# Weighting and summing the expert outputs of a decoder layer on VectorE

## The diff under test

The weighted product and the sum become one VectorE operation per 128 tokens, `res[2] = Y * weight + res`, read from the bank itself. ScalarE's `expert_out` and GpSimd's `expert_add` go, and with them the `ye` buffers. TensorE's next expert now waits for `ysum`, VectorE's semaphore. VectorE does the sum of expert u/2 - 2 ahead of its own work for each even unit u from 4 on, and the last two sums ahead of the third statistics.

```diff
@@ TensorE, down
                 elif u % FC == 0:
-                    reach(pe, "ye_r", m, u // FC)
+                    reach(pe, "ysum", m, u // FC)
...
@@ ScalarE
-            def expert_out(m, e):
-                reach(act, "w2d", m, FC * e + FC)
-                reach(act, "yadd", m, e - 1)
-                if e == 0:
-                    reach(act, "lgv", m, 13)
-                for t in range(NT):
-                    i = act.mul(ye[:, e % 2, t * D:(t + 1) * D], Y[:, t * D:(t + 1) * D], lg[:, 5, t, e:e + 1])
-                i.then_inc(done["ye_r"], 1)
...
                 act.activation(mt_u[:, u % 2, :], M[2 * u % 3][:, :], ACT.Tanh).then_inc(done["tanh_m"], 1)
-                if u >= 3 and u % 2 == 1:
-                    expert_out(m, u // 2 - 1)
...
@@ VectorE
+            def expert_sum(m, e):
+
+                reach(dve, "w2d", m, FC * e + FC)
+                if e == 0:
+                    reach(dve, "lgv", m, 13)
+                    if isinstance(m, int):
+                        dve.wait_ge(stored, 16 * m)
+                    else:
+                        dve.wait_ge(ld_tok, 16 * (m + 2))
+                reach(dve, "ysum", m, e)
+                for t in range(NT):
+                    i = dve.scalar_tensor_tensor(res[2][:, t, :], Y[:, t * D:(t + 1) * D], lg[:, 5, t, e:e + 1],
+                                                 res[1 if e == 0 else 2][:, t, :], ALU.mult, ALU.add)
+                i.then_inc(done["ysum"], 1)
+
             def unit(m, u):
                 a, k = M[2 * u % 3], M[(2 * u + 1) % 3]
+                if u >= 4 and u % 2 == 0:
+                    expert_sum(m, u // 2 - 2)
                 reach(dve, "tanh_m", m, u + 1)
...
             def statistics(k, b):
                 if k == 2:
-                    reach(dve, "yadd", b, E)
+                    expert_sum(b, E - 2)
+                    expert_sum(b, E - 1)
+                    reach(dve, "ysum", b, E)
...
@@ GpSimd
-            def expert_add(m, e):
-
-                reach(pool, "yadd", m, e)
-                reach(pool, "ye_r", m, e + 1)
...
-                pool.tensor_tensor(res[2][:, :, :], ye[:, e % 2, :].rearrange("p (t d) -> p t d", t=NT),
-                                   res[1 if e == 0 else 2][:, :, :], ALU.add).then_inc(done["yadd"], 1)
...
-                units(m, AT_SCORE)
-                if m is not None:
-                    experts_end(m)
+                if m is not None:
+                    deviation(2, m)
```

More of the change, by code:

```diff
@@ L156, in decoder_kernel @@
         stage = sb("stage", [P, 8, L])
-        mt_u, mt_h, ye = stage[:, 0:2, :], stage[:, 2:5, :], stage[:, 5:7, :]
+        mt_u, mt_h = stage[:, 0:2, :], stage[:, 2:5, :]
         win = gz[:, :, :].rearrange("p h l -> p (h l)")[:, 0:642]
@@ L204, in decoder_kernel @@
             raw_c=3, tap0=3, tanh_c=3, tanh_z=2, ecs_r=2, dd_r=8, dec=2, xtok_r=2, x1h=1, q32_r=4, mt_r=1,
-            prob=HA, x2h=1, x2c_r=1, lexp=1, tanh_m=U, ye_r=E,
+            prob=HA, x2h=1, x2c_r=1, lexp=1, tanh_m=U,
             conv=9, xs_r=3, gz_r=2, bw_r=6, m_r=2, s_r=6, y1_r=2,
@@ L209, in decoder_kernel @@
             norm0=4, norm1=4, norm2=4, x1l=1, qh_r=2, qc_r=2, qst_r=4, tmax=16, msplit=3,
-            att_r=2, rs_r=2, x2l=1, lgv=13, topv=8, moe_u=U, moe_h=U,
+            att_r=2, rs_r=2, x2l=1, lgv=13, topv=8, moe_u=U, moe_h=U, ysum=E,
             scb_r=1, copies=8, mask_r=2, csd_r=2, yg_r=2, bo_r=1, eps0=1, eps1=1, eps2=1, rstd0=1, rstd1=1, rstd2=1,
-            yadd=E,
         )
@@ L676, in units @@
                         unit(m, u)
-            def experts_end(m):
-                expert_out(m, E - 1)
             def columns(m):
@@ L819, in _ @@
                 unit(NB - 1, u)
-            experts_end(NB - 1)
         @block.vector
@@ L1268, in front @@
                     pool.tensor_tensor(ecs[:, h, :], clow[:, :], ecs[:, h, :], ALU.mult).then_inc(done["csd_r"], 1)
-                units(m, AT_COLUMNS)
                 if m is not None:
                     static_copies(b)
-                units(m, AT_GATE)
                 deviation(0, b)
@@ L1275, in front @@
                     static_copies(b)
-                units(m, AT_NORM)
                 reach(pool, "norm0", b, NT)
@@ L1294, in _ @@
             deviation(1, NB - 1)
-            for u in range(U):
-                unit(NB - 1, u)
-            experts_end(NB - 1)
+            deviation(2, NB - 1)
 def kernel(**inputs):
```

## The program it belongs to

```python
probs = jax.nn.softmax(logits.astype(jnp.float32), axis=-1)
top_w, top_e = jax.lax.top_k(probs, TOP_K)
...
top_w = (top_w / norm).astype(x.dtype)
c = jnp.sum(jax.nn.one_hot(top_e, NUM_EXPERTS, dtype=x.dtype) * top_w[..., None], axis=1)
out = jnp.zeros_like(xf)
for e in range(NUM_EXPERTS):
    h = jax.nn.silu(xf @ w1[e].T) * (xf @ v1[e].T)
    out = out + h @ w2[e] * c[:, e:e + 1]
...
x = _layernorm(x + _L0_ffn_ref(x, L0_ffn_router_w, L0_ffn_w1, L0_ffn_v1, L0_ffn_w2), axis=-1)
```

## Where the time went without the edit

| | before |
|---|---|
| time, median of 3 runs | 442.1 us (439.47 to 444.87) |
| time of the profiled execution | 444.76 us |
| its span | 443.0 us |
| TensorE matmul busy | 359.8 us (81%) |
| VectorE busy | 288.1 us (65%) |
| ScalarE busy | 200.7 us (45%) |
| GpSimd busy | 103.3 us (23%) |
| VectorE in 40 slices of the span, tenths | 1681579519888883298697952887889642656552 |
| ScalarE products (line 663), 128 of 128x128 | 36.5 us |
| GpSimd adds (line 1228), 32 of 128x512 | 40.8 us |
| chain that ended last | PE 48%, DVE 29%, issue 9%, ACT 6%, POOL 4% |

### Its profile

How to read it: one execution, slowest core, us unless ns; L and a number is a source line. 1 busy time by engine, 2 the same in 40 slices (tenths; PEclk the granted TensorE clock), 3 DMA queues, 4 the chain that set the end, 5 groups by cost and what they waited for, 6 DMA issues and landing times.

```text
span 443.0 us, 6397 instructions
## 1 busy us (share of the span) xinstructions
PE 359.8 (81%) x1984; PEld 271.0 (61%) x1984; DVE 288.1 (65%) x654; ACT 200.7 (45%) x467; POOL 103.3 (23%) x124
## 2 busy tenths in 40 slices
PE   3927953899598999994998999968999999399981
PEld 2826832335487778543887777346877773178871
DVE  1681579519888883298697952887889642656552
ACT  4516450377414537675126355771154564024451
POOL 5004044001603212316003213143041212102223
PEclk9999967599799999997699999995999999759997
DMA  8600000000000000010000000100000000000000
GB/s 269 285 12 3 0 24 0 0 1 12 2 1 1 1 1 1 0 59 0 0 0 0 0 0 0 47 12 0 0 0 0 0 0 24 0 2 0 2 0 24
DMA packets 3880, 8.69 MB, mean 20 GB/s; under 512 B 715, under 2 KB 1432, under 8 KB 3480
## 3 DMA queue, kind: packets, MB, share of 16 engines
q1 hardware_dynamic: 3864, 8.49, 5.5%
HBM read 6.92 MB, written 1.05 MB: 18 GB/s over the span
## 4 chain that ended last, share of the span: by engine, by line
PE 48%; DVE 29%; issue 9%; ACT 6%; POOL 4%; DMA 1%; DVEq 1%; POOLq 0%; ACTq 0%; SPq 0%
PE moe_y L369 9%; DVE smax L1075 6%; PE moe L353 5%; PE moe L357 5%; PE moe L354 5%; DVE res L957 3%; PE front L442 3%; PE front L511 2%; DVE rsum L1097 2%; PE front L443 2%; DVE stage L930 2%; PE front L452 2%; DVE acc L962 2%; DVE qst L1064 2%; POOL rstd L1250 2%
## 5 line engine op out<-in xcount | busy, mean ns | idle before, releaser
L1228 POOL TENSOR_TENSOR res<-stage,res 128x512 f32<-128x512 f32 x32 | 40.8, 1276 | 136.6 <-ACT stage L663 136.6
L369 PEld LDWEIGHTS moe_y<-w2s,stage 128*128 128x128 f32 x512 | 65.5, 191 | 11.3 <-ACT stage L663 7.2
L669 ACT ACTIVATE stage<-moe 128x512 f32<-128x512 f32 x64 | 38.5, 601 | 73.4 <-PE moe L357 72.1
L930 DVE SCALAR_TENSOR_TENSOR stage<-stage,moe 128x512 f32<-128x512 f32 x64 | 43.8, 684 | 41.4 <-ACT stage L669 41.0
L369 PE MATMUL moe_y<-w2s,stage 128*128 128x128 f32 x512 | 68.1, 277 | 1.6 <-ACT stage L663 1.5
L353 PE MATMUL moe<-x2H,w1H 128*128 128x512 f32 x128 | 57.0, 445 | 1.0 <-ACT x2H L684 0.7
L663 ACT ACTIVATE stage<-moe_y,lg 128x128 f32<-128x128 f32 x128 | 36.5, 368 | 42.3 <-PE moe_y L369 32.4
L357 PE MATMUL moe<-x2L,w1H 128*128 128x512 f32 x128 | 53.3, 416 | 0.1
L354 PE MATMUL moe<-x2H,w1L 128*128 128x512 f32 x128 | 53.1, 415 | 0.0
L935 DVE TENSOR_TENSOR stage<-stage,moe 128x512 f32<-128x512 f32 x64 | 44.0, 687 | 9.2 <-DVE stage L930 6.9
L706 ACT ACTIVATE pr<-front 77x512 f32<-77x512 f32 x64 | 34.9, 593 | 13.6 <-PE front L443 13.4
(11 more groups left out here) (188 smaller groups left out, 614.7 us busy)
## 6 DMA issues: line engine op xcount, KB each, us to landing
stage<-w SPq DMA_DIRECT2D x1, 1024.0 KB, 6.8
stage<-v SPq DMA_DIRECT2D x1, 1024.0 KB, 8.8
w2s<-w SPq DMA_DIRECT2D x1, 1024.0 KB, 10.8
xt<-x_tok SPq DMA_DIRECT2D x4, 256.0 KB, 3.1
out<-res SPq DMA_DIRECT2D x4, 256.0 KB, 2.5
xf<-x_feat SPq DMA_DIRECT2D x1, 768.0 KB, 6.1
pr<-xs SPq DMA_DIRECT2D x4, 128.0 KB, 2.2
gz<-w_in SPq DMA_DIRECT2D x1, 321.0 KB, 2.9
```

Of the source, the lines that this page charges most:

```text
L369: mm = pe.matmul(Y[:, t * D:(t + 1) * D], mt_h[:, u % 3, t * P:(t + 1) * P], w2s[:, u, :], start=(u % FC == 0 and t == 0), stop=(u % FC == ...
L669: act.activation(mt_u[:, u % 2, :], M[2 * u % 3][:, :], ACT.Tanh).then_inc(done["tanh_m"], 1)
L930: dve.scalar_tensor_tensor(mt_u[:, u % 2, :], mt_u[:, u % 2, :], 1.0, a[:, :], ALU.add, ALU.mult).then_inc(done["moe_u"], 1)
L1228: pool.tensor_tensor(res[2][:, :, :], ye[:, e % 2, :].rearrange("p (t d) -> p t d", t=NT), res[1 if e == 0 else 2][:, :, :], ALU.add).then ...
```

## A guess before measuring

TensorE and VectorE were taken to hold each other in the passes, with TensorE full in the tail. +3.2 us a pass, 9.6 in three, plus 1.7 in the tail gave 11.3 us: 453 us, range 446 to 461.

## On the chip

New time over old: 1.053, so slower.

The changed kernel takes 465.8 us (median of 4 runs, 464.8 to 467.9) against 442.7 us before (439.5 to 444.9): ratio 1.053, 95% interval 1.046 to 1.061. It is slower, by about twice what was forecast.

What follows compares the result with a forecast made beforehand.

Steps and rivals of the forecast that it cites:

- the 1.1 us for a sum: VectorE's price per expert sum, from four normalising operations at 1.11 us; 32 experts add about 35 us to VectorE.
- the slices that the forecast read as 8 or 9 tenths: VectorE's timeline slices from the router to the row maxima in the three passes, read as showing it nearly full.
- The fourth sum: Expert 3's sum behind the row maxima's split: TensorE's next down product follows it, ahead of the transposes; 2.1 us a pass.
- the other three sums at 1.1 us each: Sums of the other three of experts 0 to 3, in VectorE's full stretch of a pass: 3.3 us together.
- 0.9 that the normalising would give back: In each pass, normalising that took 1.98 us beside GpSimd's add falls to 1.11: 0.9 us back.
- The 1.3 us saved at the end of each pass: The last GpSimd add, 1.26 us behind the products, leaves the path: -1.3 us a pass.
- The tail: Last batch's experts, run alone: +0.4 us each for seven, about 3 us, less 1.3 at the end; 1.7 us.
- The other side of the forecast: Passes' sums hide in VectorE's waits on TensorE; only the saved adds show, 437 us; faster by over 1%: chance 0.06.

## Looking back

### Why the prediction was right in direction and half the size

Forecast were 453 us (446 to 461); the kernel took 465.8. The slower outcome and the 1.1 us for a sum (1.13 measured) were right. VectorE was nearly full as forecast, but only from the residual add to the split (busy 22.4 of 25.5 us in pass 2 before), and TensorE was as full there (23.2); the slices that the forecast read as 8 or 9 tenths range from 6 to 9 in the second and third pass. The sum of the terms was wrong.

**Main cause.** The change lets VectorE release the one bank of the down products, and VectorE's queue has other work first. TensorE stood idle 24.8 us in front of down products until a sum was done, against 1.6 us behind ScalarE's products before. With the same operations only moved earlier in VectorE's queue the wait fell to 9.6 us and the kernel took 450.8 us, 15 us less than the changed kernel. With the same operations added to the kernel before, but with ScalarE still releasing the bank, it took 448.3 us. About 22 of the 24.8 us stand behind four sums of each pass, those of experts 0 to 3; they are called first to fourth here.

**The fourth sum: right, where the clock held.** It stands behind the split of the row maxima. Forecast were 2.1 us there (sum, then down product, then transposes), and 1.3 us back at the end of the pass. In pass 1 the stretch from split to last normalising went from 25.18 to 25.84 us, +0.7 where the two terms gave +0.8. In passes 2 and 3 it took 27.4 us, at a lower clock (below).

**The step that failed: the other three sums at 1.1 us each, as mere VectorE work.** The first two were put at 2.2 us, less 0.9 that the normalising would give back. The stretch with both, from residual add to row maxima, grew by 2.0 us. The normalising did fall from 1.98 to 1.11 us, but it was over at 236.95 us of pass 2, and its transposes came at 237.78: TensorE, held back 2.19 us by the first sum, still had a unit and a down product to do. The third, behind four row maxima, cost 2.7 to 2.9 us instead of 1.1: TensorE stood 2.3 us and then ran at a lower clock, and the next maxima waited for its score products. With the same operations in the kernel before and the bank still released by ScalarE, the first two cost 0.0 to 0.2 us and the third 1.05. So for the third the forecast price was that of the work alone, and for the first two even that was put too high. The hand-over, counted for the fourth sum only, was left out for these three.

**A term that was missing: the gap at the branch back.** With 32 more operations in its loop body VectorE stands 3.0 us at each of two branches back, before the next pass's first convolution. It goes when VectorE's loop is written out (start to start 1.03 us again), and it appears when only operations and their waits are added to the kernel before. By the Trainium skill, "Runtime: NRT & Kernel Launch", section "Instruction fetch mechanics", a taken branch whose target lies outside the held window of instructions waits for a fetch. The instruction queue agrees, with 0.15 MB moved against 0.07 before and 0.08 with the loop written out. About 1.9 us of each gap was on the path, as the stretch from normalising to reciprocal shows: 10.8 us with the gap, 8.9 without it.

**The 1.3 us saved at the end of each pass: hardly earned.** They were forecast because the last GpSimd add leaves the path. It did, and the last normalising came 1.5 us earlier after the split: 25.18 us in the kernel before with VectorE's loop written out, 23.72 in the changed kernel with that loop written out and the sums moved. But the reciprocal behind it then waited for TensorE, and came 8.94 us after the normalising instead of 7.73, so 1.2 of the 1.5 us went back. It is earned only at the very end.

**A part that came with the waits: the clock.** Behind the wait for the third sum the granted clock fell in every pass. Windows of the changed kernel from that wait's end on, in passes 1 and 2 (length, then busy time and count of PE, PEld, DVE, ACT and POOL, then the granted clock):

```profile
154.40:158.40 4.00, 3.87 (x16) 3.58 (x17) 2.99 (x7) 0.00 (x0) 0.00 (x0) 0.60 0.01 4
253.60:257.60 4.00, 3.92 (x16) 3.63 (x17) 2.94 (x7) 0.00 (x0) 0.00 (x0) 0.58 0.00 0
```

Pass 3 shows 0.57. A 512-column matmul at 256.12 us took 0.63 us, where others take 0.39: the lower of the two clock levels, 1.2 GHz. Among the row maxima of pass 2 the kernel before (249 to 253 us), the changed kernel with the sums moved (247.5 to 256.5) and the kernel before with the operations added (246.6 to 254.2) all show 1.00. How much of the third sum's 2.7 to 2.9 us is the clock's is not shown.

Behind the fourth sum the clock fell in passes 2 and 3 only, and there the stretch from split to normalising took 27.4 us, 1.6 more than in pass 1. Windows around that sum in passes 1, 2 and 3:

```profile
162.60:168.60 6.00, 4.75 (x31) 4.15 (x32) 4.08 (x12) 1.57 (x3) 0.00 (x0) 1.00 0.00 0
261.80:267.80 6.00, 4.65 (x21) 4.03 (x22) 3.35 (x10) 1.18 (x2) 0.00 (x0) 0.72 0.00 0
365.00:371.00 6.00, 5.17 (x25) 4.37 (x26) 3.07 (x7) 1.19 (x2) 0.00 (x0) 0.72 0.00 0
```

The 0.72 of passes 2 and 3 is again a part of the time at the lower level (a 512-column matmul at 265.11 us took 0.63 us). In pass 2 TensorE had stood idle 2.27 and 1.93 us before the down products of the third and fourth sum. With the sums moved, and waits of 0.7 us, the clock was 1.00 there in all three passes. But it was also 1.00 in pass 1 of the changed kernel, with idle times of 2.25 and 1.80 us, and in all three passes with only VectorE's loop written out, where TensorE still waited 22.7 us in all. What makes it fall behind the fourth sum in one pass and not in another stays open.

**The tail: size right, balance small.** In the last batch's experts, which run alone, forecast were +0.4 us an expert; 5.02 us instead of 4.69 is +0.33, and 1.4 us came back at the end (sum to statistics 1.16 us, where product and add took 2.58). From the first reciprocal behind the last pass to the end, 0.7 us were lost in all, where 1.7 were forecast.

**In sum**, pass 1 took 6.6 us more and pass 2 took 10.2 us more (forecast 3.2 each). In pass 2: 2.0 us up to the row maxima, 2.8 in them, 2.3 up to the normalising, 3.1 from there to the reciprocal. The other side of the forecast, sums hidden in VectorE's waits on TensorE for 437 us, did not come about: from residual add to split of pass 2 before, VectorE waited for TensorE only once, 0.19 us, and the sums made new waits for TensorE.

### What to carry to other kernels

When a bank's reader moves to another engine, look where in that engine's queue the read will stand, not only at what it costs: the producer waits for everything ahead of it, and whatever the producer has behind the wait is late as well. Put the read right behind the point where its data come, ahead of long work that does not need it. If the loop body of an engine grows, look for idle time after its branch back that no engine ended.

### What was not expected of the hardware

- A gap of 3.0 to 3.1 us on VectorE at the branch back, with 184 recorded operations a pass where 152 showed none.
- The kernel before ran in 434.2 us with only VectorE's loop written out, against 439.7. The granted clock in the state and output products rose from 0.83 to 0.98 in pass 2; why stays open. The row maxima took 10.58 instead of 11.04 us: idle times of up to 0.19 us before the second operation of a unit, 36 in the kernel before, were gone.
- The granted clock fell to 0.57 to 0.60 over four us behind idle times of TensorE of 2.3 us, in all three passes.
- The 32 step products of the first front took about 3.9 us in some executions and 6.8 in others, and the first front's residual add came at 49 to 50 us or at about 54. That is of the size of the 4 to 5 us between runs of one kernel.
